# Three copies of the scatter sums in place of four, in loops of 48 items

**Profile.** The page is one execution under the profiler, slowest core; times in us unless marked ns, Lnnn a source line. Parts: engine busy times, 40 slices in busy tenths (PEclk is TensorE's granted clock), DMA queues, the critical chain, the costliest instruction groups (busy, mean ns, idle before and its releaser), DMA issues. The chain is left out here.

```text
span 6293.5 us, 110357 instructions
## 1 busy us (share of the span) xinstructions
PE 4451.1 (71%) x21433; PEld 3388.8 (54%) x21434; DVE 3500.8 (56%) x11121; ACT 1898.4 (30%) x5420; POOL 3684.8 (59%) x3284
## 2 busy tenths in 40 slices
PE   3888888888545566566777777777776677777777
PEld 2666666666334444444556666656665555555555
DVE  6655656556452232223556666666666666666666
ACT  3222222222112222222332222222224344343433
POOL 2888888888536666666145555555551555555552
PEclk9555555555577777777888888898888777777778
DMA  5656555556624444444344444444442222222221
GB/s 163 96 90 93 90 90 93 90 90 93 115 71 150 154 153 153 152 154 153 108 133 140 139 138 143 138 142 137 141 142 61 43 42 42 42 43 42 42 42 49
DMA packets 789017, 659.35 MB, mean 105 GB/s; under 512 B 409548, under 2 KB 678827, under 8 KB 787282
## 3 DMA queue, kind: packets, MB, share of 16 engines
q0 software_dynamic: 211152, 281.46, 21.9%
q1 hardware_dynamic: 574902, 374.38, 20.5%
q10 hardware_dynamic: 2812, 2.00, 0.1%
HBM read 461.08 MB, written 227.98 MB: 109 GB/s over the span
## 5 line engine op out<-in xcount | busy, mean ns | idle before, releaser
L697 POOL DMA_INDIRECT sums<-work,idx x832 | 1289.1, 1549 | 323.9 <-issue 189.2
L1464 DVE TENSOR_TENSOR x_and_big<-psum,x_and_big 128x129 f32 (+2 forms) x2496 | 829.2, 332 | 1003.4 <-remote 391.8
L729 POOL DMA_INDIRECT G<-table,src_it x832 | 825.8, 993 | 794.4 <-DVE work L1556 478.4
L729 POOL DMA_INDIRECT G<-table,work x782 | 760.5, 973 | 612.1 <-DVE work L1627 371.0
L729 POOL DMA_INDIRECT x_and_big<-table,work x782 | 743.4, 951 | 462.6 <-issue 199.0
L866 PE MATMUL psum<-work 128*128 128x128 f32 x1664 | 624.7, 478 | 195.5 <-DVE work L1511 110.0
L958 PE MATMUL psum<-x_and_big,oh 128*128 x1664 | 589.9, 517 | 75.6 <-ACT x_and_big L1165 38.2
L1111 ACT ACTIVATE work<-psum,work 128x128 f32<-128x128 f32 x832 | 305.8, 368 | 1070.7 <-PE psum L858 674.5
L866 PEld LDWEIGHTS psum<-work 128*128 128x128 f32 x1664 | 409.1, 305 | 383.8 <-DVE work L1511 243.2
L1451 DVE TENSOR_TENSOR oh<-iota,rel_it 128x512 f32<-128x512 f32 x625 | 434.1, 695 | 324.0 <-remote 234.2
L858 PE MATMUL psum<-x_and_big,work 128*128 x1664 | 586.7, 455 | 0.0
(11 more groups left out here) (234 smaller groups left out, 7775.4 us busy)
## 6 DMA issues: line engine op xcount, KB each, us to landing
e_pre<-work SPq DMA_DIRECT2D x208, 512.0 KB
work<-e_pre SPq DMA_DIRECT2D x208, 512.0 KB
G<-e_meta SPq DMA_DIRECT2D x832, 64.0 KB
work<-e_a SPq DMA_DIRECT2D x832, 32.0 KB
e_a<-in_edge_attr_dram SPq DMA_DIRECT2D x51, 488.0 KB
sums<-work,idx POOLq DMA_INDIRECT x832
G<-table,src_it POOLq DMA_INDIRECT x832
sums<-x_and_big POOLq DMA_DIRECT2D x4, 3264.0 KB
```

What stands on the lines that cost most here:

```text
L697: pool.indirect_dma_start(sums[k % COPIES], bass.IndirectOffsetOnAxis(ap=idx[:, k:k + 1], axis=0), z_out[:, k, :], None, compute_op=ALU.ad ...
L729: pool.indirect_dma_start(to, None, tab, bass.IndirectOffsetOnAxis(ap=of[:, n:n + 1], axis=0)).then_inc(quad_in[n // 4 % 4], 16)
L1464: v.tensor_tensor(to, ps, to, ALU.add).then_inc(EDGE[layer]["acc_done"], 1)
```

**Starting point.**

| what | before |
|---|---|
| median of 3 runs | 6304.69 us (6298.18 to 6313.18) |
| profiled execution | 6295.1 us, span 6293.5 us |
| layer 0's scatters, first and last start | 141.7 and 1682.4 us |
| GpSimd busy (whole span) | 3684.8 us (59%), of it the 832 scatters 1289.1 us |
| VectorE busy | 3500.8 us (56%) |
| TensorE matmul busy | 4451.1 us (71%) |
| mean granted clock | 0.726 |

**Reference program.**

```python
def _L0_gnn_ref(x, A_indices, A_values, W, gamma, beta, m, n):
    rows, cols = (A_indices[0], A_indices[1])
    gathered = x[cols] * A_values[:, None]
    h = jax.ops.segment_sum(gathered, rows, num_segments=m)
    h = jnp.einsum('md,od->mo', h, W)
    mean = jnp.mean(h, axis=0)
    var = jnp.var(h, axis=0)
    h = (h - mean) * jax.lax.rsqrt(var + BN_EPS) * gamma + beta
    return jax.nn.relu(h)
...
edge_index = jnp.stack([src, dst])
h = jnp.maximum(_layernorm(x, axis=-1), 0.0)
x = x + _L0_gnn_ref(h, edge_index, edge_weight, L0_gnn_W, L0_gnn_gamma, L0_gnn_beta, 6250, 6250)
```

**Patch.** Item i goes to copy i % 3. As 48 is a multiple of both 16 and 3, the loops of GpSimd and VectorE run 48 items a turn (17 turns and 16 items outside); the other engines keep their turns of 16. VectorE's wait before it writes a slot is for the scatter 19 bodies back in place of 18. The fourth table, its zeroing, its five loads and five of the fifteen adds of the batch norm go.

```diff
-COPIES = 4
+COPIES = 3
+SPAN = COPIES * RING
+TURNS = (ITEMS - RING) // SPAN
...
                 held(pool, scattered[k % COPIES], uses[1])
-                pool.indirect_dma_start(sums[k % COPIES], bass.IndirectOffsetOnAxis(ap=idx[:, k:k + 1], axis=0),
-                                        z_out[:, k, :], None, compute_op=ALU.add).then_inc(scattered[k % COPIES], 16)
-            with pool.Fori(0, ITEMS // RING) as turn:
-                for k in range(RING):
-                    scatter(turn, k, turn * RING + k,
-                            (turn * 2 + k // GROUP + 1, turn * (16 * RING // COPIES) + 16 * (k // COPIES + 1)))
+                pool.indirect_dma_start(sums[k % COPIES], bass.IndirectOffsetOnAxis(ap=idx[:, k % RING:k % RING + 1], axis=0),
+                                        z_out[:, k % RING, :], None, compute_op=ALU.add).then_inc(scattered[k % COPIES], 16)
+            with pool.Fori(0, TURNS) as turn:
+                for k in range(SPAN):
+                    scatter(turn, k, turn * SPAN + k,
+                            (turn * (SPAN // GROUP) + k // GROUP + 1, turn * (16 * RING) + 16 * (k // COPIES + 1)))
+            for k in range(RING):
+                scatter(TURNS, k, TURNS * SPAN + k,
+                        (TURNS * (SPAN // GROUP) + k // GROUP + 1, TURNS * (16 * RING) + 16 * (k // COPIES + 1)))
...
                         if live(6 + RING):
 
-                            dve.wait_ge(scattered[s % COPIES], turn * (16 // COPIES) + 16 * ((k - 6) // COPIES - 1))
+                            dve.wait_ge(scattered[k % COPIES], span * (16 * RING) + 16 * ((k - 6) // COPIES + 3))
...
                             for c in range(COPIES):
-                                dve.wait_ge(scattered[c], n * (16 // COPIES) - (16 // COPIES) * 13)
+                                dve.wait_ge(scattered[c], span * (16 * RING) + 16 * (1 + -(-(k - 1 - c) // COPIES)))
...
-                edge_steps(dve, 6, lambda turn: None, body)
+                for k in range(RING):
+                    body(k, k, 0, lambda lag: k >= lag)
+                with dve.Fori(0, TURNS) as span:
+                    for k in range(SPAN):
+                        body(span * SPAN + (RING + k), k, span * SPAN + RING, lambda lag: True, span)
+                for k in range(6):
+                    body(ITEMS + k, k, ITEMS, lambda lag: k < lag, TURNS)
...
                 def total(c):
-                    dve.wait_ge(ph["pair_done"], 2 * c + 2)
+                    dve.wait_ge(ph["pair_done"], c + 1)
                     v.tensor_tensor(part(0, c), part(0, c), part(2, c), ALU.add).then_inc(ph["total_done"], 1)
 
                 for c in range(5):
                     dve.wait_ge(sums_in[c], SUMS_BEFORE + 16 * COPIES)
                     v.tensor_tensor(part(0, c), part(0, c), part(1, c), ALU.add).then_inc(ph["pair_done"], 1)
-                    v.tensor_tensor(part(2, c), part(2, c), part(3, c), ALU.add).then_inc(ph["pair_done"], 1)
```

More of the change, by code:

```diff
@@ L58 @@
 assert 0 < FIRST and FIRST % 16 == 0
+assert ITEMS == RING + TURNS * SPAN
 assert ITEMS <= META and EP * EC == E and NBT % 2 == 0 and QUADS % 8 == 0
@@ L696, in scatter @@
                 held(pool, scattered[k % COPIES], uses[1])
-                pool.indirect_dma_start(sums[k % COPIES], bass.IndirectOffsetOnAxis(ap=idx[:, k:k + 1], axis=0),
-                                        z_out[:, k, :], None, compute_op=ALU.add).then_inc(scattered[k % COPIES], 16)
-            with pool.Fori(0, ITEMS // RING) as turn:
-                for k in range(RING):
-                    scatter(turn, k, turn * RING + k,
-                            (turn * 2 + k // GROUP + 1, turn * (16 * RING // COPIES) + 16 * (k // COPIES + 1)))
+                pool.indirect_dma_start(sums[k % COPIES], bass.IndirectOffsetOnAxis(ap=idx[:, k % RING:k % RING + 1], axis=0),
[7 more added lines that the diff above has]
+                        (TURNS * (SPAN // GROUP) + k // GROUP + 1, TURNS * (16 * RING) + 16 * (k // COPIES + 1)))
             for k in range(COPIES):
-                pool.wait_ge(scattered[k], 16 * (ITEMS // COPIES + 1))
+                pool.wait_ge(scattered[k], 16 * ((ITEMS - k + COPIES - 1) // COPIES + 1))
             barrier(pool)
@@ L1489, in edges0, with body @@
                 link(v.tensor_scalar(to_spare[:], to_spare[:], float(NBT * P), None, ALU.add))
-                def body(n, k, turn, live):
+                def body(n, k, turn, live, span=0):
                     if live(0):
@@ L1494, in body @@
                             dve.wait_ge(ph["t_done"], n - RING + 1)
-                        v.tensor_scalar(oh[:, k, :], iota[:], rel_it[:, bass.ds(n, 1)], None,
+                        v.tensor_scalar(oh[:, k % RING, :], iota[:], rel_it[:, bass.ds(n, 1)], None,
                                         ALU.is_equal).then_inc(ph["oh_ready"], 1)
```

**Estimate beforehand.** The prediction took GpSimd to pace layer 0's edge loop (1.85 us an item) and SyncE the batch norm's start. It summed -11.2 - 1.4 - 1 + 3, about -11 us, to 6293 us, between 6276 and 6328.

**Effect.** New time over old: 1.0019, so close to no change.

| what | before | after |
|---|---|---|
| median of 42 runs each | 6301.04 us | 6312.64 us |
| ratio after / before | | 1.0019 (95% interval 1.0012 to 1.0026) |
| profiled execution, span | 6293.5 us | 6295.5 us |
| first scatter starts | 141.7 us | 139.4 us |
| last scatter starts | 1682.4 us | 1707.3 us |

The kernel is about 12 us slower. The forecast was 11 us faster. The 6312.6 us lie inside the range of the forecast (6276 to 6328), but the time moved the other way.

A forecast was written before the change was run, and what follows sets the result against it.

The forecast's parts named there:

- The batch norm: Batch norm start: three loads a chunk in place of four save 11.2 us, one add less 1.4 us.
- the term for added waits: GpSimd's scatters in layer 0's edge loop: nearly all waits end unseen; 0 to 20 us added, 3 likely.
- the bound: Layer 0's edge loop, three copies: a scatter must land within about 3 x 1.85 - 0.3 = 5.25 us of its start.
- The strongest way to the other side: Edge loop: late landings or instruction stalls on GpSimd; stalls put at 35 to 40 us, about 6330 us; slower had chance 0.23.
- landings often come too late: Rival's first half, edge loop: landings often exceed 5.25 us after the scatter's start; no separate size or chance.
- loop bodies of 48 items starve GpSimd of instructions: Rival's second half, edge loop: 2 us at each of 17 turns, or 0.05 us an item, 35 to 40 us.
- The chunks: Batch norm start: VectorE's chunks come every 6.75 us in place of 9.0; five chunks save 11.2 us.
- The add's 1.4 us: Batch norm, behind the last landing: one add of VectorE goes, saving 1.4 us.
- The pace: Batch norm start: paced by SyncE, 20 loads in 41.85 us, 2.1 us each.
- The zeroing: Before the barrier at 88.83 us: zeroing one copy less ends at most 1.5 us of idle time; 1 us put in.

**Why the prediction was wrong, and where it was right.**

**The main cause.** Before the change GpSimd issued a scatter every 1.85 us in layer 0's edge loop, and no landing held it up. With four copies a scatter needs the one four back, begun 7.4 us earlier; with three it needs the one three back, begun 5.55 us earlier. In 60 of 832 cases that one landed too late, and the waits added 27.2 us, as GpSimd paces this stage and has no slack. The batch norm gave back 12.3 us and the start 2.3 us, so layer 1 began 12.6 us later, and the median went from 6301.0 to 6312.6 us (ratio 1.0019, interval 1.0012 to 1.0026). Shown apart: with four copies and loops of 16, and only the wait moved from four to three scatters back, the stretch of the scatters grew by 30.4 us and the ratio to the kernel before was 1.0049 (1.0033 to 1.0066).

**The step that failed** is the term for added waits. The prediction took nearly all waits to end unseen, and put in 3 us, within 0 to 20; 27.2 us were measured. It failed twice over.

First, the distribution. Three landings read off VectorE's waits (5.2, 4.7 and 3.3 us) were taken for the range of 832. The trace of before shows 261, wherever a landing released a copy of VectorE: their median is 4.54 us from the scatter's start to the copy's, the 90th percentile 5.03 us, the longest 6.06 us. One of them, in the timeline of the kernel before (the copy is that of item 431, which waits for the scatter of item 419, above it):

```profile
918.71 1.55 POOL L697 DMA_INDIRECT sums<-work,idx  x1 [0.30 <-issue]
...
924.60 0.29 DVE L1511 COPY work<-psum 128x128 f32<-128x128 f32 x1 [1.74 <-DMA sums<-work,idx]
```

Here 5.9 us pass, harmless for a wait four scatters back and a loss of 1 us for one three back.

Second, the bound. It was worked out as 3 x 1.85 - 0.3 = 5.25 us, with the idle time that stands before every scatter as the time from a landing to the next start. That 0.30 us is what is seen when GpSimd's waits have ended long before. Where a wait ends late, the scatter starts 0.67 to 0.79 us after VectorE's copy that the same landing released, as pairs of the two in the kernel with the wait moved to three scatters back, and in one with only two copies, show. So in the terms in which the landings were read, the bound is 3 x 1.85 - 0.67 = 4.88 us.

Together: of the 261 landings that the kernel before shows, 19 are over 5.25 us, by 4.5 us in sum, and 37 are over 4.88 us, by 14.6 us in sum. (A late start moves the scatters behind it as well; followed through in order, the 14.6 us become 14.0.) These are floors, as a landing shows only where VectorE waited for it. The first could be had before the change: a cost of at least 4.5 us, more than the 3 us put in, read off less than a third of the scatters. The second could not, since the 0.67 us are seen only in kernels whose waits end late. The 14.0 us already take up nearly all of the 14.6 us that the batch norm and the start gave back.

The Trainium skill says in "DMA: Bandwidth & Descriptors", under "Latency and other measured facts", that the access latency of HBM is 0.2 us on average and 2 us at high load. The traces show landings that differ by about 3 us in the same loop (3.3 to 6.5 us from a scatter's start), but no run here separates the memory's part from that of the queues.

**The strongest way to the other side** had two halves. The first, that landings often come too late, is what happened, at 27 us in place of the 35 to 40 us named for the whole. The second, that loop bodies of 48 items starve GpSimd of instructions, did not: with four copies in such loops 0.99 MB of instructions were fetched in the stretch where 0.04 MB had been, yet no idle time between two scatters was over 0.31 us and the stretch was 1540.8 us against 1540.7.

The Trainium skill's "Runtime: NRT & Kernel Launch", under "Instruction fetch mechanics", says that a taken branch whose target is not in the window held makes the engine wait for a fetch. The fetches are in the trace; a stall of GpSimd is not.

**The batch norm** came out in size, 12.6 us forecast (five chunks of 2.2 us and one add of 1.4 us) and 12.3 us measured, and in part by luck. The chunks were right: 11.2 us forecast, 11.5 us measured. The add's 1.4 us did not show, because TensorE's last matmuls of the sums took 7.6 us where they had taken 6.0; and 1.0 us that was not forecast was won between the last scatter and the first load (6.3 us there with three copies, 7.3 to 7.4 us in three kernels with four, 5.7 us with two). In two other kernels with four copies those matmuls took 7.2 us and the whole way from the last scatter to GpSimd's memset that opens layer 1 was 117.5 and 117.7 us in place of 116.2, so the saving is better given as 12 to 14 us. The pace was put down to SyncE's issue of a load (2.1 us); it is the transfers' (640 KB at 290 GB/s, 2.26 us each, with the DMA engines full). The sum did not suffer, as it went by the chunks' measured 9.0 us.

**The zeroing** was put at 1 us, and the barrier's wait fell by 1.0 us. The first scatter came 2.3 us earlier, but the rest of that is scatter between executions: other kernels with three copies, two copies and four copies began their scatters at 141.1, 141.8 and 141.0 to 141.7 us.

**What stays open:** why a landing is late. With the copying of edge attributes moved out of the loop the first 770 scatters had 16.4 us of waits in place of 25.9, in one execution each, and with the copies in place 43 of 57 late starts lay within 12 us of a turn's first copy, where 40% of the scatters lie. So the copies seem to have a part, but 48 late starts remained without them. The rest may come from the loads of 64 KB an item, the scatters of each other, or the memory; none of these was tried.

**What to carry to other kernels.**

Where a buffer's depth covers a transfer's latency, the depth is sized by the tail of the latency and not by its median, above all on the engine that paces the stage: take all landings that the trace shows, not three, price those beyond the new bound, and hold the sum for a floor where the trace shows only some of them. The time from a late landing to the next instruction is not the idle time seen where waits end early (here 0.7 and 0.3 us). The pace of a row of transfers is read from when their data are used and from the rate of the DMA engines, not from the time to issue them. A saving at the end of a stage (here 12 us once) is small beside a fraction of a microsecond on some of 832 steps. Before a longer loop body is blamed, look whether the idle times of its engine changed at all; more instruction traffic alone proves nothing.

**What the runs showed of the hardware.**

Scatters with add of 128 rows of 512 B, one each 1.85 us, landed 3.3 to 6.5 us after they began, by VectorE's copies that they released; every scatter of the kernel before was down within the 7.1 us that its waits allow.

A wait of GpSimd that ended long before its turn left 0.30 us between two scatters. One that ended late left mostly 0.67 to 0.79 us between a copy of VectorE that the same landing released and the scatter. So, with landings read off such copies, a late one costs some 0.4 us more than its lateness by the first number.

A loop body of 48 scatters on GpSimd (and its counterpart on VectorE) was fetched anew at each of 17 turns, and cost GpSimd nothing that the trace shows.

Fifteen or twenty loads of 640 KB from DRAM, issued one behind the other by SyncE every 2.0 to 2.1 us, moved 290 GB/s and came in at 2.25 us each.
